# Softmax attention of a vision tower: a shared score weight on 63 features, and half-size TensorE tiles

### What is the reference?

```python
def _layernorm(x, axis=-1, eps=1e-05):
    m = jnp.mean(x, axis=axis, keepdims=True)
    v = jnp.var(x, axis=axis, keepdims=True)
    return (x - m) / jnp.sqrt(v + eps)

def _L1_attn_ref(x, Wq, Wk, Wv):
    q = jnp.einsum('bnd,ed->bne', x, Wq)
    k = jnp.einsum('bnd,ed->bne', x, Wk)
    v = jnp.einsum('bnd,ed->bne', x, Wv)
    energy = jnp.einsum('bqd,bkd->bqk', q, k)
    scaling = jnp.asarray(x.shape[-1] ** (-0.5), x.dtype)
    att = jax.nn.softmax(energy, axis=-1) * scaling
    out = jnp.einsum('bqk,bkv->bqv', att, v)
    return out
...
    h = h + _L1_attn_ref(_layernorm(h, axis=-1), L1_attn_Wq, L1_attn_Wk, L1_attn_Wv)
```

### What was edited?

The query and key weights become one matrix. Scores are the product of the tokens x with u = W x. Since the 64 normalised features sum to zero, the first is dropped: the weights have the first feature's column subtracted, and row 0 of each half holds a constant one in x and the negated maximum in u. Both x and u are held twice, on partitions 0 to 63 and 64 to 127, split into high and low parts. A score tile is three products (high-high, low-high, high-low), each as two matmuls of 64 features: the lower rows for columns 0 to 511, the upper rows for columns 512 to 1023. The value projection is taken away: the exponentials weight the normalised tokens themselves, two token tiles at a time, one into output rows 0 to 63, the other into rows 64 to 127; the value weight, the sum of the two halves and the denominator come from one float32 product after that (`w_out`). The maxima are moved by a transpose instead of a matmul with the identity. VectorE's subtractions and its copy of the sums have 128 partitions instead of 64 and 65; one subtraction, one memset and one small scaling an image are gone, as are two of ScalarE's copies and the copy of the values, while its copy of the maxima is two copies. The order of TensorE's work and the work ahead of the first image are rearranged, and the latter uses both slots of `ps_s` in turn. The core of the diff:

```diff
-    nc, U = tw.nc, 3
+    nc, U, V4 = tw.nc, 3, 4
...
+        ln = Norm(st, 2, xn=[None, None])
+        xn2 = [st.sb(f"xn2{i}", [P, NT, 2, D]) for i in range(V4)]
+        w_diff = st.sb("w_diff", [D, 3, P])
+        w_score = st.sb("w_score", [P, P], F32R)
+        w_out = st.sb("w_out", [P, D + 1])
+        xh = [st.sb(f"xh{u}", [P, S], F32R) for u in range(U)]
+        xl = [st.sb(f"xl{u}", [P, S], F32R) for u in range(U)]
+        uh = [st.sb(f"uh{u}", [P, S], F32R) for u in range(U)]
+        ul = [st.sb(f"ul{u}", [P, S], F32R) for u in range(U)]
...
+                def scores_weights(q):
+                    u = q % U
+                    pe.wait_ge(x_lo.sem, x_lo.now(q))
...
+                        for part in (xh, xl):
+                            last = nc.tensor.matmul(ps_x[:, 512 * c:512 * c + 512], w_score[:, :],
+                                                    part[u][:, 512 * c:512 * c + 512],
+                                                    start=part is xh, stop=part is xl)
+                    last.then_inc(u_mm.sem, 1)
+                def products(slot, pairs, t):
+                    for k, (w, x) in enumerate(pairs):
+                        for c in range(2):
+                            rows = slice(D * c, D * c + D)
+                            last = nc.tensor.matmul(ps_s[:, slot, 512 * c:512 * c + 512], w[rows, P * t:P * t + P],
+                                                    x[rows, 512 * c:512 * c + 512], start=k == 0, stop=k == 2)
+                    return last
+                def scores(q, t, slot=0, depth=1):
+                    u = q % U
                     if t == 0:
...
+                        pe.wait_ge(u_lo.sem, u_lo.now(q))
+                    pe.wait_ge(s1_max.sem, s1_max.before(q * NT + t, depth))
+                    products(slot, ((uh[u], xh[u]), (ul[u], xh[u]), (uh[u], xl[u])), t).then_inc(s1_mm.sem, 1)
...
+                def scores_t(q, t):
+                    u = q % U
...
+                    products(1, ((xh[u], uh[u]), (xh[u], ul[u]), (xl[u], uh[u])), t).then_inc(s2_mm.sem, 1)
+                def weighed(q, j):
+                    pe.wait_ge(s2_exp.sem, s2_exp.now(q * NT + 2 * j + 1))
+                    if j == 0:
                         pe.wait_ge(oT_sb.sem, oT_sb.before(q, 1))
...
+                        for k in range(2):
+                            t = 2 * j + k
+                            last = nc.tensor.matmul(ps_o[D * k:D * k + D, cols], xn2[q % V4][:, t, 0, :],
+                                                    probs[:, t % 4, cols], start=j == 0, stop=j == PAIRS - 1,
+                                                    tile_position=(0, D * k))
                     last.then_inc(pv_mm.sem, 1)
...
+                def maxima(q):
...
-                        last = nc.tensor.matmul(ps_x[0:1, P * t:P * t + P], neg_max[:, t:t + 1], tw.ct("ident"),
-                                                start=True, stop=True)
+                        last = nc.tensor.transpose(ps_x[0:1, P * t:P * t + P], neg_max[:, t:t + 1], tw.ct("ident"))
                     last.then_inc(m_mm.sem, 1)
...
-                        last = nc.tensor.transpose(ps_x[:, P * t:P * t + 65], oT[:, P * t:P * t + P],
-                                                   tw.c[0:65, CONSTS["ident"][1]:CONSTS["ident"][1] + 65])
+                        last = nc.tensor.matmul(ps_x[:, P * t:P * t + D + 1], oT[:, P * t:P * t + P], w_out[:, :],
+                                                start=True, stop=True)
                     last.then_inc(o_tr.sem, 1)
...
+                def body(q, ahead):
...
+                            scores(q + 1, t)
+                        if t == 0 and q:
+                            weighed(q - 1, PAIRS - 1)
+                        scores_t(q, t)
+                        if t in (3, 5, 7):
+                            weighed(q, (t - 3) // 2)
+                        if t == 1 and q:
                             outputs(q - 1)
...
-                    weighed(q, u, NT - 1)
+                        if t == 2 and ahead >= 2:
+                            pe.wait_ge(o_sb.sem, o_sb.before(q, 1))
+                            tokens_t(q + 2)
+                        if t == 4 and ahead >= 2:
+                            scores_weights(q + 2)
...
+                        pe.wait_ge(u_lo.sem, u_lo.now(q + 2))
+                    if ahead >= 1:
+                        pe.wait_ge(o_sb.sem, o_sb.before(q, 1))
+                        maxima(q + 1)
...
+                    scores(0, t, t % 2, 2)
+                    if t == EARLY_TOKENS - 1:
+                        tokens_t(1)
+                    if t == EARLY_SCORES - 1:
+                        scores_weights(1)
+                pe.wait_ge(u_lo.sem, u_lo.now(1))
+                maxima(0)
...
+                    nc.scalar.copy(xh[q % U][:, :], ps_x[:, :]).then_inc(x_hi.sem, 1)
...
+                def weights_high(q):
+                    act.wait_ge(u_mm.sem, u_mm.now(q))
+                    nc.scalar.copy(uh[q % U][:, :], ps_x[:, :]).then_inc(u_hi.sem, 1)
...
+                def maxima(q):
...
+                    nc.scalar.copy(uh[q % U][0:1, 0:512], ps_x[0:1, 0:512])
+                    nc.scalar.copy(uh[q % U][D:D + 1, 512:S], ps_x[0:1, 512:S]).then_inc(m_sb.sem, 1)
...
+                        act.wait_ge(pv_mm.sem, pv_mm.before(k // 2, 2))
                         nc.scalar.activation(probs[:, t % 4, :], ps_s[:, 1, :], ACT.Exp).then_inc(s2_exp.sem, 1)
...
+                        if t == 2 and ahead >= 2:
+                            tokens_high(q + 2)
+                        if t == 4 and ahead >= 2:
+                            weights_high(q + 2)
+                        if t == 6 and ahead >= 3:
+                            ln.square(act, q + 3, (q + 3) % 2)
...
+                def rest(q, hi, lo, tile, high):
...
+                    nc.vector.tensor_tensor(tile[q % U][:, :], ps_x[:, :], high[q % U][:, :], ALU.subtract
+                                            ).then_inc(lo.sem, 1)
...
+                    dve.wait_ge(pv_mm.sem, pv_mm.now(q * PAIRS + PAIRS - 1))
                     dve.wait_ge(o_tr.sem, o_tr.before(q, 1))
-                    nc.vector.tensor_copy(oT[:, :], ps_o[0:65, :]).then_inc(oT_sb.sem, 1)
+                    nc.vector.tensor_copy(oT[:, :], ps_o[:, :]).then_inc(oT_sb.sem, 1)
...
+                    nc.vector.reciprocal(inv[:, :], pt[:, :, D]).then_inc(rec.sem, 1)
...
+                    nc.vector.tensor_tensor(o[:, :, :], pt[:, :, 0:D], bc(inv[:, :], D), ALU.mult
                                             ).then_inc(o_sb.sem, 1)
...
+                        if t == 0 and q:
+                            gather(q - 1)
+                        if t == 1 and q:
                             outputs(q - 1)
...
+                        if t == 3 and ahead >= 2:
+                            rest(q + 2, x_hi, x_lo, xl, xh)
+                        if t == 5 and ahead >= 2:
+                            rest(q + 2, u_hi, u_lo, ul, uh)
+                        if t == 6 and ahead >= 3:
+                            ln.center(dve, q + 3, (q + 3) % 2, ln.out)
+                    if ahead >= 3:
+                        ln.variance(dve, q + 3, (q + 3) % 2)
...
+                    ln.inverse_root(pool, q, q % 2)
+                    pool.wait_ge(ln.rstd.sem, ln.rstd.now(q))
+                    if q >= V4:
+                        pool.wait_ge(pv_mm.sem, pv_mm.now((q - V4 + 1) * PAIRS - 1))
+                    for k in range(2):
+                        last = nc.gpsimd.tensor_tensor(xn2[q % V4][:, :, k, 1:D], ln.xc[q % 2][:, :, 1:D],
+                                                       bc(ln.stat[q % 2][:, 4, :], D - 1), ALU.mult)
+                    last.then_inc(ln.out.sem, 1)
```

More of the change, by code:

```diff
@@ L42 @@
      ("rw1", 128, 33), ("rb1", 33, 1), ("rw2", 33, E6), ("ew1", 128, E6 * D), ("eb1", 128, 3), ("ew2", 128, 3 * 128), ("eb2", 128, 3),
-     ("ew3", 128, 3 * D), ("eb3", 32 + E6, D), ("wqq", 128, 128), ("wkk", 128, 128), ("wv1", 128, 64),
+     ("ew3", 128, 3 * D), ("eb3", 32 + E6, D), ("wq2", 64, 128), ("wk2", 64, 128), ("wv2", 64, 128),
      ])
@@ L956, in softmax_attention @@
 def softmax_attention(tw):
-    nc, U = tw.nc, 3
+    nc, U, V4 = tw.nc, 3, 4
     with Stage(tw, "att") as st:
[L962 to L971, removed]
+        ln = Norm(st, 2, xn=[None, None])
[7 more added lines that the diff above has]
+        ul = [st.sb(f"ul{u}", [P, S], F32R) for u in range(U)]
         neg_max = st.sb("neg_max", [P, NT])
         probs = st.sb("probs", [P, 4, S])
-        oT = st.sb("oT", [65, S])
-        inv = st.sb("inv", [P, 2, NT])
+        oT = st.sb("oT", [P, S])
+        inv = st.sb("inv", [P, NT])
         o = st.sb("o", [P, NT, D])
@@ L979, in softmax_attention, with ahead_of @@
         ps_o = st.ps("ps_o", [P, S])
[L980 to L993, removed]
+        w_sub, w_mm, w_hi, w_lo, w_outs, zeros, ones, one_x = (
```

(215 more changed lines are left out.)

23 lines of the change are left out of this document (4 added, 19 removed).

### What does the profiler show before the change?

One profiled execution on the slowest core, in us unless ns is written; L12 is line 12 of the kernel. 1 busy time (PEld: TensorE's weight loads), 2 busy tenths in 40 slices (PEclk: granted clock), 3 DMA queues, 4 the chain that ended last, 5 costly groups with the idle time before them and its releaser, 6 DMA issues.

```text
span 3921.6 us, 64255 instructions
## 1 busy us (share of the span) xinstructions
PE 3449.8 (88%) x25148; PEld 1884.8 (48%) x25148; DVE 2600.7 (66%) x4041; ACT 1991.4 (51%) x2840; POOL 1282.6 (33%) x1924
## 2 busy tenths in 40 slices
PE   8877788867999996799999999999999999999994
PEld 5367544434555553344444444444444444444442
DVE  0156355554555543688888888888888888888881
ACT  0033345532333332366666666666666666666662
POOL 0023111101111112124544445444454454544445
PEclk9955699987999996799999999999999999999996
DMA  6300000000000000221222122212222222222210
GB/s 249 137 1 1 1 1 1 1 1 0 1 1 1 1 1 8 50 39 36 45 45 39 37 41 42 45 36 37 45 45 38 40 40 45 42 39 38 41 31 6
DMA packets 64281, 131.85 MB, mean 34 GB/s; under 512 B 38233, under 2 KB 38361, under 8 KB 61913
## 3 DMA queue, kind: packets, MB, share of 16 engines
q1 hardware_dynamic: 63979, 127.73, 15.0%
HBM read 38.48 MB, written 4.19 MB: 11 GB/s over the span
## 4 chain that ended last, share of the span: by engine, by line
PE 36%; DVE 13%; ACT 6%; issue 4%; POOL 1%; SPq 0%; DMA 0%; POOLq 0%; DVEq 0%
PE exp_ps_o L1666 11%; PE exp_ring L1650 8%; DVE exp_neg_max L1960 7%; PE exp_ring L1627 6%; ACT exp_probs L1844 5%; PE exp_ps_m L1697 3%; PE exp_ring L1639 2%; PE exp_ps_m L1753 1%; DVE exp_oT L1985 1%; PE exp_ps_m L1719 1%; PE exp_ps_m L1681 1%; PE exp_ps_m L1714 1%; ACT exp_fT L1879 1%; DVE exp_q_lo L1997 1%; PE exp_ps_m L1729 1%
## 5 line engine op out<-in xcount | busy, mean ns | idle before, releaser
L1960 DVE TENSOR_REDUCE exp_neg_max<-exp_ring 128x2 f32<-128x1024 f32 (+3 forms) x1536 | 1447.2, 952 | 291.2 <-PE exp_ring L1639 193.7
L1844 ACT ACTIVATE exp_probs<-exp_ring 128x1024 f32<-128x1024 f32 (+3 forms) x1536 | 1225.3, 808 | 657.9 <-PE exp_ring L1650 650.1
L2197 POOL TENSOR_SCALAR_AFFINE_SELECT exp_probs<-exp_probs 128x256 f32<-128x256 f32 x1024 | 415.4, 406 | 1212.9 <-ACT exp_probs L1844 1207.9
L1650 PE MATMUL exp_ring<-exp_q,exp_k 64*128 64x512 f32 (+3 forms) x3072 | 714.1, 442 | 54.9 <-DVE exp_neg_max L1960 45.0
L1627 PE MATMUL exp_ring<-exp_k,exp_q 63*128 63x512 f32 (+3 forms) x3072 | 603.1, 378 | 98.2 <-ACT exp_probs L1844 71.9
L1666 PE MATMUL exp_ps_o<-exp_probs,exp_v 128*32 128x512 f32 (+3 forms) x6144 | 660.7, 502 | 3.7 <-POOL exp_probs L2197 3.0
L1650 PEld LDWEIGHTS exp_ring<-exp_q,exp_k 64*128 64x128 f32 x3072 | 304.6, 184 | 636.3 <-DVE exp_neg_max L1960 304.5
L1627 PEld LDWEIGHTS exp_ring<-exp_k,exp_q 63*128 63x128 f32 x3072 | 304.9, 188 | 201.3 <-ACT exp_probs L1844 125.3
L1639 PE MATMUL exp_ring<-exp_masks 64*128 64x128 bf16 x4096 | 308.7, 224 | 0.0
L1202 DVE TENSOR_REDUCE att_neg_max<-att_ps_s 128x1 f32<-128x1024 f32 x128 | 156.3, 1221 | 140.1 <-PE att_ps_s L1040 139.3
L1064 PE MATMUL att_ps_o<-att_probs,att_v 128*65 128x512 f32 x512 | 238.8, 594 | 0.0
(11 more groups left out here) (301 smaller groups left out, 4982.0 us busy)
## 6 DMA issues: line engine op xcount, KB each, us to landing
tok_x<-x SPq DMA_DIRECT2D x16, 2176.0 KB, 8.7
exp_q<-exp_q_hi SPq DMA_DIRECT2D x512, 64.0 KB, 2.3
exp_k<-exp_k_hi SPq DMA_DIRECT2D x128, 128.0 KB, 2.4
exp_q<-exp_q_lo SPq DMA_DIRECT2D x256, 64.0 KB, 2.3
exp_k<-exp_k_lo SPq DMA_DIRECT2D x128, 64.0 KB, 2.4
exp_live<-exp_sees SPq DMA_DIRECT2D x256, 32.0 KB, 2.0
exp_q<-exp_m_rows SPq DMA_DIRECT2D x256, 4.0 KB
out<-exp_o SPq DMA_DIRECT2D x16, 256.0 KB, 2.7
```

The lines of the kernel that those rows point to most:

```text
L1650: last = nc.tensor.matmul(slot[:, e, 0:w], k_in[n][64 * e:64 * e + 64, P * kb:P * kb + P], q_in[n][j][64 * e:64 * e + 64, q0:q0 + w], star ...
L1844: nc.scalar.activation(probs[:, step % 3, 2 * j:2 * j + 2, 0:w], ring[(2 * p) % 3][:, :, 0:w], ACT.Exp, scale=float(DH) ** 0.5).then_inc(s ...
L1960: nc.vector.tensor_reduce(neg_max[:, c, 2 * j:2 * j + 2, qb], ring[(2 * p + 1) % 3][:, :, 0:w], axis=AX_X, op=ALU.max, negate=True).then_i ...
L2197: nc.gpsimd.affine_select(block, block, pattern=[[0, 2], [1, P]], base=0, channel_multiplier=-1, compare_op=ALU.is_ge, fill=zero).then_inc ...
```

### What were the times without the change?

| | before |
|---|---|
| time, median of 3 runs | 3957.75 us (3950.81 to 3961.65) |
| time of the profiled execution | 3923.34 us, span 3921.6 us |
| PE busy over the span | 3449.8 us (88%) |
| DVE busy | 2600.7 us (66%) |
| ACT busy | 1991.4 us (51%) |
| POOL busy | 1282.6 us (33%) |
| granted TensorE clock, mean | 0.926 |
| granted clock, 1100 to 1480 us (softmax attention) | 1.00 |
| granted clock, 1520 to 1560 us (next stage begins) | 0.50 |

### What was predicted before the run?

The prediction took TensorE to bound the softmax attention, 35.8 us an image falling to 25.5 with waits. Sixteen images save about 165 us, the start some 15: 180 us off 3957.75 gives 3778 us, between 3735 and 3850.

### Faster or slower?

The edit saved 5.4% of the run time.

| | before | after |
|---|---|---|
| median time | 3959.7 us (3950.81 to 3974.81, 4 runs) | 3743.39 us (3727.88 to 3768.17, 4 runs) |
| ratio, 95% interval | | 0.9456 [0.9396, 0.9516] |
| span of the profiled execution | 3921.6 us | 3745.0 us |
| granted TensorE clock, mean | 0.926 | 0.923 |

The kernel is 5.4% faster, some 216 us. The first lines of the page after: PE lost 160 us of busy time, DVE 46, ACT 37.

A forecast was written before the change was run, and what follows sets the result against it.

The forecast's parts named there:

- the sums of two token tiles: Softmax attention's sums on TensorE: 13.7 us an image before, estimated at 7.6 us in column halves, 6 us less.
- what TensorE saves counts: Softmax attention: TensorE sets the pace at 35.8 us an image, so its savings count until another engine is the limit.
- TensorE's need: TensorE's work in the softmax attention after the change: about 25 us an image.
- 0.27 us a pair: Two half-height score matmuls following each other: three pairs 0.8 us a tile, 12.9 us an image, 2 us less.
- the dropped products: Projections taken off TensorE, four matmuls at 0.23 us and the values: about 3 us saved an image.
- the output product: The attention's output product on TensorE: 1 us more an image.
- The waits: Score tiles wait for the maximum before, opening waits that TensorE's queue hid: 25.5 us an image in all.
- the shorter start: The start of the softmax attention stage: some 15 us saved.
- A lower clock in the emptier loop: Emptier TensorE granted half the clock: 50 us an image, about 4185 us; any slower time had chance 0.04.
- The milder way: Half-height pairs don't overlap in TensorE: costs 9.5 us an image, leaving about 3930 us; no chance of its own given.

### Why was the prediction right, and which terms were off?

**The main cause.** The softmax attention was limited by TensorE's issue time, the time in which it starts its matmuls one after another, and still is. The change lets two half-size matmuls run in TensorE at once, and that pays for the extra matmuls of its algebra and more: the period of an image falls from 35.87 to 26.14 us, 156 us over 16 images. When all score matmuls were put on the same 64 rows and all sums into the same 64 output rows, with all else as changed, the period was 42.79 us and the kernel took 4049.14 us, slower than the kernel before (1.025 [1.0222, 1.0277]). With the scores alone so placed it was 35.77 us. So the scores side by side are worth 9.6 us an image and the sums 7.0, and 6.9 us of that is spent on the rest of the change, which has three score products instead of two and a longer output product; the products that it drops are counted in, and put back unused they cost 2.35 us.

The Trainium skill, in "TensorE: Matmul & The Clock Gate", Part 3 (Packing small matmuls), says that matmuls in different row or column groups of the array run concurrently. This case's trace agrees: two half-height matmuls of 512 columns every 0.23 us, and 0.46 us when both are on the same rows; the sums of two token tiles 1.86 us in two halves of the output rows, and 3.58 us in the same half.

**The limit.** The forecast held that what TensorE saves counts, by the trace of the kernel before, in which TensorE hardly waited and VectorE idled before its maxima. That was right: with the removed products put back unused the period rose by 2.35 us for 2.4 us of work.

**TensorE's need.** The forecast put it at 25 us an image, from two rows of a later stage that already used half-height and quarter-width matmuls. Measured: 25.0 us, against 35.4 before. Of its terms, 0.27 us a pair was 0.23 inside a group of tiles and 0.32 to 0.35 at its ends, about 0.8 us a tile in all, as forecast; the sums of two token tiles were 1.86 us where 1.9 was estimated. Two smaller terms were off: the dropped products, forecast at about 3 us, were worth 2.35, and the output product costs about 1.3 us more (2.0 us busy an image against 0.7, over 1000 to 1250 us of both traces) where 1 was forecast. That the need was met to 0.1 us is partly luck: the forecast's savings add up to 10.9 us where 10.4 were measured, and it took them from the period of 35.8 us and not from TensorE's 35.4.

**The waits.** The forecast allowed 0.5 us an image for waits that TensorE's queue had hidden. TensorE's idle time is 1.1 us an image, so the period came out at 26.1 and not 25.5 us, and 16 images saved 156 instead of 165 us. The forecast named the wait for VectorE's maxima. The groups of 1000 to 1250 us show a second one, for ScalarE's exponentials (6.3 and 4.3 us of the 250, so 0.7 and 0.4 us an image):

```profile
L1016 PE MATMUL att_ps_s<-att_xh,att_uh 64*128 64x512 f32 x150 | 36.4, 482 | 6.3 <-DVE att_neg_max L1167 6.3
L1016 PE MATMUL att_ps_s<-att_uh,att_xh 64*128 64x512 f32 x150 | 31.7, 419 | 4.3 <-ACT att_probs L1131 4.3
```

**The start: the term that was mis-sized.** The forecast gave 15 us to the shorter start; start and end together saved 45. From the end of the block before to the first copy of the sums the time fell from 119.5 to 63.4 us, and one period's 9.7 us is part of that. With the start put back in turn (tokens and score weights of the first two images, then the first image's score tiles one by one in one PSUM slot) 16.5 us came back. Most of the rest, some 30 us, lies ahead of the first maximum of the first image. In VectorE's timelines of the kernel before and of the changed kernel that maximum starts at 905.47 and 887.01 us:

```profile
905.47 1.22 DVE L1202 TENSOR_REDUCE att_neg_max<-att_ps_s 128x1 f32<-128x1024 f32 x1
```
```profile
887.01 2.42 DVE L1167 TENSOR_REDUCE att_neg_max<-att_ps_s 128x1 f32<-128x1024 f32 x2 [1.82 <-PE att_ps_s L1016]
```

In the kernel before that is 55.9 us behind the last residual of the previous block (849.6 us), in the changed kernel 22.4 us (864.6 us), and with the start in turn it was 29.3 us. Up to there the granted clock was 0.50 to 0.67 in the 10 us windows of all three. So some 27 us went, at a like clock, with preparation that the other two lack: in the kernel before nine memsets of 0.91 us and two chains of query, key and value projections with their copies, image 0's and then image 1's, run ahead of the first score tile, and between the two TensorE waits 6.05 us for image 1's normalisation. What each of these gave was not measured alone.

Behind the first maximum the clock differs, as the windows of PE show (busy us and matmuls, then the granted clock). In the kernel before it stayed at 0.50 (1.2 GHz) through all of the start, with TensorE half idle in waits for VectorE's and ScalarE's copies, and rose only as the loop began at 935 us:

```profile
880.00:890.00 10.00, 2.51 (x11) 0.50 0.00 1
890.00:900.00 10.00, 4.26 (x9) 0.50 0.00 0
...
920.00:930.00 10.00, 6.22 (x12) 0.50 0.00 0
930.00:940.00 10.00, 8.96 (x35) 0.74 0.01 2
```

In the changed kernel it was at 1.00 from 890 us, ten microseconds before the loop began at 901 us:

```profile
870.00:880.00 10.00, 1.94 (x8) 0.50 0.01 2
880.00:890.00 10.00, 6.80 (x26) 0.53 0.00 0
890.00:900.00 10.00, 6.36 (x40) 1.00 0.00 0
```

How much the higher clock gave behind the first maximum, and why it rose earlier, stays open.

**The rivals.** A lower clock in the emptier loop was the forecast's way to a slower time. TensorE is hardly emptier there: it is busy for 96% of the time, against 99% before, and the granted clock of the loop is 1.00. The milder way, half-height pairs that don't overlap, was priced at 9.5 us an image. With the scores alone on the same rows it cost 9.6, so the price was right; the pairs do overlap.

The sum, 180 us forecast against 201 us of the stage in the traces, was thus short by 30 us in the start and long by 9 us in the loop, two errors that cancel in part. The medians differ by 216 us, with an interval of 192 to 239 (4.84 to 6.04% of 3959.7); the 15 us beyond the stage's 201 are within what the stages that the change doesn't touch vary by, 24 us between the two profiled executions. The median of 3743.39 us lies only 8 us above the lower end of the range, 3735 us.

### What carries over to other kernels?

Where TensorE's issue time is the limit, count slots of matmul time and not matmuls or flops: a product with 64 features or 64 output rows that shares the array with its twin cost about half a slot here, so an algebra with more products can win. Look for a stage of the same kernel that already packs its matmuls, and take the price of a pair from its timeline. And size the start of a stage from the trace step by step, at the clock that its rows show: here start and end gave 45 of the 201 us, 33.5 of them ahead of the first maximum.

### What did the runs show of the hardware?

Groups of half-height matmuls cost extra at both ends. Inside a group a pair takes 0.23 us; the first pair after the sums or another full-height product takes 0.34 to 0.35 (1101.23 to 1101.58), and the last pair before them 0.32 (1102.52 to 1102.84), so about 0.2 us a group. Between the full-height scores and sums of the kernel before no such gap stands: the last score matmul before the sums held 0.23 us, from 1306.30 us to their start at 1306.53.

```profile
1306.30 0.39 PE L1053 MATMUL att_ps_s<-att_qm,att_kl 128*128 128x512 f32 x1
```

The Trainium skill, in "TensorEngine Tiling (Array Packing)", Key Properties, says that a change of the tiling mode drains TensorE; this trace agrees, with about 0.1 us on the scores' side of each change. The extra is not the half height's alone: behind the products of the maxima, which have one output row, the first full-height score matmul of the kernel before took 0.34 us too (1301.98 to 1302.32).

The granted clock did not follow TensorE's busy share in every start. With the scores on one half of the rows, the windows show TensorE busy for 88 to 100% from 890 us on, and the clock at 0.50 until about 940 us:

```profile
890.00:900.00 10.00, 10.00 (x26) 0.50 0.00 0
...
920.00:930.00 10.00, 10.00 (x28) 0.50 0.01 2
930.00:940.00 10.00, 10.00 (x25) 0.51 0.00 0
940.00:950.00 10.00, 10.00 (x43) 1.00 0.00 0
```

So that run's start, 97.0 us, is longer by the clock (23 to 28 matmuls in 10 us at 0.50 from 890 us on, 43 at 1.00) as well as by its matmuls, and only its period is used above.
